# DLRM tower on one core: the layers moved half a group forward, table splits read from PSUM, weights and dense features loaded in parts

**Profiler page.** The page is one execution under the profiler, slowest core; times in us unless marked ns, Lnnn a source line. Parts: engine busy times, 40 slices in busy tenths (PEclk is TensorE's granted clock), DMA queues, the critical chain, the costliest instruction groups (busy, mean ns, idle before and its releaser), DMA issues.

```text
span 382.2 us, 13200 instructions
## 1 busy us (share of the span) xinstructions
PE 335.4 (88%) x6088; PEld 301.5 (79%) x6088; DVE 184.2 (48%) x90; ACT 124.8 (33%) x215; POOL 259.7 (68%) x275
## 2 busy tenths in 40 slices
PE   0788867686799899999799999999999999999995
PEld 0778757676788789889788898889888898888774
DVE  3899990337442297227532497227824396200000
ACT  2343441242223341334233341324222343324211
POOL 4877877777777777777777777777777777760200
PEclk9999995799899999999899999999999999999999
DMA  7766536944422445126421445125432533250400
GB/s 203 174 166 175 147 80 163 283 153 121 117 73 57 156 114 138 51 58 203 132 73 50 157 122 130 57 57 196 109 101 56 190 82 82 92 175 22 161 17 0
DMA packets 31460, 44.86 MB, mean 117 GB/s; under 512 B 17843, under 2 KB 23219, under 8 KB 31406
## 3 DMA queue, kind: packets, MB, share of 16 engines
q1 hardware_dynamic: 22038, 26.32, 22.9%
q0 software_dynamic: 8576, 17.44, 17.2%
q10 hardware_dynamic: 792, 0.26, 0.4%
HBM read 33.50 MB, written 10.49 MB: 115 GB/s over the span
## 4 chain that ended last, share of the span: by engine, by line
PE 56%; POOL 28%; issue 10%; DMA 3%; DVE 2%; ACT 1%; ACTq 0%; DVEq 0%
POOL rows L324 27%; PE look_ps L354 20%; PE mid_ps L392 10%; PE layer_ps L410 10%; PE layer_ps L419 7%; PE mid_ps L366 5%; PE layer_ps L407 3%; DVE match L523 2%; POOL extra L335 2%; DMA rows<-in_table,index 1%; DMA index<-in_index 1%; PE layer_ps L427 1%; ACT hidden L602 0%; ACT hidden L596 0%; ACTq L216 0%
## 5 line engine op out<-in xcount | busy, mean ns | idle before, releaser
L324 POOL DMA_INDIRECT rows<-in_table,index x256 | 248.2, 970 | 81.8 <-issue 75.0
L523 DVE TENSOR_TENSOR match<-look_ids,row_number_ps 125x2048 fp32r<-125x2048 int16 x76 | 172.6, 2286 | 141.5 <-PE look_ps L354 135.4
L354 PE MATMUL look_ps<-match,table_high 125*128 125x256 f32 x608 | 159.9, 299 | 19.3 <-DVE table_low L531 17.5
L354 PE MATMUL look_ps<-match,table_low 125*128 125x256 f32 x608 | 153.7, 289 | 0.0
L354 PEld LDWEIGHTS look_ps<-match,table_high 125*128 125x128 f32 x608 | 120.7, 198 | 24.0 <-issue 14.3
L354 PEld LDWEIGHTS look_ps<-match,table_low 125*128 125x128 f32 x608 | 120.8, 199 | 0.2 <-issue 0.2
L392 PEld LDWEIGHTS mid_ps<-turned 128*32 128x32 f32 x4096 | 46.3, 111 | 18.1 <-issue 14.5
L392 PE MATMUL mid_ps<-turned 128*32 128x27 f32 x4096 | 55.5, 197 | 4.9 <-ACT turned L580 1.5
L366 PE MATMUL mid_ps<-identity,rows 128*128 128x128 f32 x256 | 42.1, 289 | 16.6 <-DMA rows<-in_table,index 14.0
L565 ACT COPY turned<-look_ps 128x512 f32<-128x512 f32 (+1 forms) x40 | 31.8, 795 | 71.7 <-PE look_ps L354 71.7
L576 ACT COPY turned<-mid_ps 128x512 f32<-128x512 f32 x64 | 42.7, 673 | 26.2 <-PE mid_ps L366 25.8
(11 more groups left out here) (25 smaller groups left out, 52.1 us busy)
## 6 DMA issues: line engine op xcount, KB each, us to landing
scratch<-grams SPq DMA_DIRECT2D x8, 864.0 KB, 3.8
look_ids<-in_look_rows SPq DMA_DIRECT2D x40, 128.0 KB
rows<-in_table,index POOLq DMA_INDIRECT x256
scratch<-grams SPq DMA_DIRECT2D x8, 416.0 KB, 5.1
pairs<-scratch SPq DMA_DIRECT2D x88, 29.2 KB
grams<-in_table SPq DMA_DIRECT2D x4, 448.0 KB
pairs<-in_table SPq DMA_DIRECT2D x3, 448.0 KB
hidden<-in_table SPq DMA_DIRECT2D x3, 448.0 KB
```

Source lines behind the costliest of these rows:

```text
L324: pool.indirect_dma_start(out=rows[j % 2][:, at, :], out_offset=None, in_=tables[GATHERED[at]], in_offset=bass.IndirectOffsetOnAxis(ap=ind ...
L354: last = nc.tensor.matmul(look_ps[pair % 2][:, r % 2, :], part[0:table_rows, r, c, :], match[number % 2][0:table_rows, c, :], start=(c == ...
L523: nc.vector.tensor_tensor(match[number % 2][0:table_rows], look_ids[b][0:table_rows, r % 2].unsqueeze(1).broadcast_to(shape), row_number_p ...
```

**Timings so far.**

| what | value |
|---|---|
| time, median of 3 | 382.77 us |
| profiled execution | 384.17 us, span 382.2 us |
| TensorE busy | 335.4 us (88%) |
| VectorE, ScalarE, GpSimd busy | 184.2, 124.8, 259.7 us |
| TensorE busy in 60 to 95, 95 to 130, 130 to 165 us | 25.68, 32.12, 33.06 of 35 us |
| TensorE busy in 205 to 245, 245 to 285 us | 39.26, 38.83 of 40 us |
| TensorE's transposes waited for gathered rows | 14.0 us, 8 times; 2.1 us, once, after 184 us |
| granted TensorE clock in 60 to 95 us, and from 205 us on | 0.84, 1.00 |
| a pair load, from issue to landing | 2.2 us |

**Computes.**

```python
e = jnp.stack([tbl_0[ids[:, 0]], tbl_1[ids[:, 1]], ..., tbl_25[ids[:, 25]]], axis=1)   # 2048 x 26 x 128
combined = jnp.concatenate([dense_features[:, None, :], e], axis=1)
interactions = jnp.einsum('bnd,bmd->bnm', combined, combined)
interactions_flat = interactions[:, _TRIU_I, _TRIU_J]
z = jnp.concatenate([dense_features, interactions_flat], axis=1)
h = jnp.concatenate([z, r_dense_features], axis=1)          # 2048 x 607
h = jnp.maximum(h @ W_top1 + b_top1, 0.0)                    # 607 x 512
h = jnp.maximum(h @ W_top2 + b_top2, 0.0)                    # 512 x 256
y = h @ W_top3
```

**Change tried.** Three things are altered. The layers of group g-1 (before: of g-2) stand in the stretch of group g: layer 1 and 2 in its second half, among the last turns, and layer 3 at the start of the next stretch; the last group's order is laid out anew. The splits of the tables read the raw table from a copy in PSUM that ScalarE makes, in the banks of the layers. SyncE sends the weights and the dense features behind four successive grams of group 0, the dense features of group 1 on their own. The look of a step now stands ahead of its turn.

```diff
         mid_ps = [psum(f"mid_ps{b}", [P, BANK]) for b in range(3)]
-        layer_ps = [psum(f"layer_ps{b}", [P, 2, N]) for b in range(2)]
+        layer_ps = psum("layer_ps", [P, 2, 2, N])
         row_number_ps = psum("row_number_ps", [P, PARTS])
+        raw_ps = layer_ps[0:table_rows].rearrange("p h o n -> p (h o n)")
 
         first_index_in = sem("first_index_in")
...
@@ -229,7 +233,7 @@
             def load_raw(r):
                 b = r % RAWS
                 rows_of = tables[LOOKED[r]].rearrange("(p c) d -> p (c d)", c=PARTS)
-                after(sp, tables_split, r - RAWS + 1)
+                after(sp, raw_copied, r - RAWS + 1)
                 sp.dma_start(raw[b][0:SPREAD], rows_of[0:SPREAD]).then_inc(raw_in[b], 16)
                 sp.dma_start(raw[b][SPREAD:table_rows], rows_of[SPREAD:table_rows]).then_inc(raw_in[b], 16)
 
@@ -276,29 +280,32 @@
 
             sp.wait_ge(gram_done, 1)
             load_look_ids(2, 0)
-            sp.dma_start(dense[:, N:], dense_t[:, N:]).then_inc(dense_rest_in, 16)
             load_look_ids(2, 1)
             sp.dma_start(w1_dense_sum[:], w1_dense[:, 0, :]).then_inc(w1_dense_in, 16)
             sp.dma_start(w1_dense_second, w1_dense[:, 1, :]).then_inc(w1_dense_in, 16)
+            sp.wait_ge(gram_done, 2)
             load_look_ids(2, 2)
+            sp.dma_start(dense[:, N:2 * N], dense_t[:, N:2 * N]).then_inc(dense_second_in, 16)
             sp.dma_start(w1_pairs_sb[0:CHUNK_ROWS], w1_pairs).then_inc(weights_in, 16)
             sp.dma_start(b1_sb[:], b1).then_inc(weights_in, 16)
+            sp.wait_ge(gram_done, 3)
             sp.dma_start(w2_sb[:], w2).then_inc(weights_in, 16)
             sp.dma_start(b2_sb[:], b2).then_inc(weights_in, 16)
             sp.dma_start(w3_sb[:], w3).then_inc(weights_in, 16)
+            sp.wait_ge(gram_done, 4)
+            sp.dma_start(dense[:, 2 * N:], dense_t[:, 2 * N:]).then_inc(dense_rest_in, 16)
             for g in range(1, groups):
                 if g + 1 < groups:
                     load_look_ids(g + 1, 3)
                 repack(g - 1)
                 if g + 1 < groups:
                     load_look_ids(g + 1, 4)
-                if g >= 2 and g + 1 < groups:
+                if g >= 2:
                     store_y(g - 2)
                 if g + 2 < groups:
                     for q in range(AHEAD // 2):
                         load_look_ids(g + 2, q)
             repack(groups - 1)
-            store_y(groups - 3)
             store_y(groups - 2)
             store_y(groups - 1)
...
@@ -445,70 +452,73 @@
             turn(0, 7)
             pe.wait_ge(dense_in, 16)
             for g in range(1, groups - 1):
+                gram(g - 1, 0)
+                look(g, 6)
+                if g >= 2:
+                    layer3(g - 2)
+                turn(g, 0)
+                gram(g - 1, 1)
+                look(g, 7)
+                turn(g, 1)
+                gram(g - 1, 2)
+                look(g, 8)
+                turn(g, 2)
+                gram(g - 1, 3)
+                if g not in EXTRA:
+                    look(g, 9)
+                turn(g, 3)
+                look(g + 1, 0)
+                if g in EXTRA:
+                    turn_extra(g)
+                look(g + 1, 1)
+                turn(g, 4)
+                look(g + 1, 2)
+                look(g + 1, 3)
+                turn(g, 5)
+                look(g + 1, 4)
+                if g == 3:
+                    pe.wait_ge(dense_rest_in, 16)
                 if g == 2:
-                    pe.wait_ge(dense_rest_in, 16)
+                    pe.wait_ge(dense_second_in, 16)
+                if g == 1:
                     pe.wait_ge(weights_summed, 1)
                     pe.wait_ge(weights_in, WEIGHT_DMAS)
-                gram(g - 1, 0)
-                turn(g, 0)
-                look(g, 6)
-                if g >= 2:
-                    layer1(g - 2, 0)
-                    layer1(g - 2, 1)
-                gram(g - 1, 1)
-                turn(g, 1)
-                look(g, 7)
-                if g >= 2:
-                    layer1(g - 2, 2)
-                    layer1(g - 2, 3)
-                gram(g - 1, 2)
-                turn(g, 2)
-                look(g, 8)
-                if g >= 2:
-                    layer2(g - 2)
-                gram(g - 1, 3)
-                turn(g, 3)
-                if g in EXTRA:
-                    turn_extra(g)
-                else:
-                    look(g, 9)
-                if g >= 2:
-                    layer3(g - 2)
-                turn(g, 4)
-                look(g + 1, 0)
-                look(g + 1, 1)
-                turn(g, 5)
-                look(g + 1, 2)
+                layer1(g - 1, 0)
+                layer1(g - 1, 1)
                 turn(g, 6)
-                look(g + 1, 3)
+                layer1(g - 1, 2)
+                layer1(g - 1, 3)
+                look(g + 1, 5)
                 turn(g, 7)
-                look(g + 1, 4)
-                look(g + 1, 5)
+                layer2(g - 1)
 
             g = groups - 1
-            for k in range(STEPS):
+            gram(g - 1, 0)
+            look(g, 6)
+            layer3(g - 2)
+            turn(g, 0)
+            for k in range(1, STEPS):
                 gram(g - 1, k)
+                look(g, AHEAD + k)
                 turn(g, k)
-                look(g, AHEAD + k)
-            layer1(g - 2, 0)
-            layer1(g - 2, 1)
             gram(g, 0)
-            layer1(g - 2, 2)
-            gram(g, 1)
             turn(g, 4)
             turn(g, 5)
+            gram(g, 1)
+            layer1(g - 1, 0)
             turn(g, 6)
+            layer1(g - 1, 1)
             turn(g, 7)
-            layer1(g - 2, 3)
             gram(g, 2)
-            layer2(g - 2)
+            layer1(g - 1, 2)
             gram(g, 3)
-            layer3(g - 2)
-            for g in (groups - 2, groups - 1):
-                for o in range(L1):
-                    layer1(g, o)
-                layer2(g)
-                layer3(g)
+            layer1(g - 1, 3)
+            layer2(g - 1)
+            layer3(g - 1)
+            for o in range(L1):
+                layer1(g, o)
+            layer2(g)
+            layer3(g)
 
         @block.vector
         def _(dve):
...
             def split_low(r):
-                dve.wait_ge(tables_high, r + 1)
-                nc.vector.tensor_tensor(table_low[0:table_rows, r].rearrange("p c d -> p (c d)"), raw[r % RAWS],
+                dve.wait_ge(raw_copied, r + 1)
+                nc.vector.tensor_tensor(table_low[0:table_rows, r].rearrange("p c d -> p (c d)"), raw_ps,
                                         table_high[0:table_rows, r].bitcast(fp32).rearrange("p c d -> p (c d)"),
...
             def split_high(r):
                 act.wait_ge(raw_in[r % RAWS], 2 * 16 * (r // RAWS + 1))
                 nc.scalar.copy(table_high[0:table_rows, r].rearrange("p c d -> p (c d)"),
-                               raw[r % RAWS]).then_inc(tables_high, 1)
+                               raw[r % RAWS])
+
+            def copy_raw(r):
+
+                after(act, tables_split, r)
+                nc.scalar.copy(raw_ps, raw[r % RAWS]).then_inc(raw_copied, 1)
 
             def take_look(g, pair):
...
                                 index_t[:, COLUMNS:]).then_inc(index_in, 16)
-            for r in range(RAWS):
-                split_high(r)
+            split_high(0)
+            copy_raw(0)
+            split_high(1)
+            copy_raw(1)
+            split_high(2)
             for r in range(AHEAD):
                 if r % 2 == 1:
                     take_look(0, r // 2)
@@ -620,11 +640,14 @@
                 split_high(r + RAWS)
                 if r > 0:
                     take_turned(0, r - 1)
+                copy_raw(r + 2)
             split_high(9)
             take_extra(0)
             take_look(0, 3)
+            copy_raw(8)
             take_turned(0, 5)
             take_turned(0, 6)
+            copy_raw(9)
             take_look(0, 4)
             take_turned(0, 7)
             act.wait_ge(dense_in, 16)
...
             act.wait_ge(tables_split, LOOKS)
             for g in range(1, groups - 1):
+                if g >= 2:
+                    relu2(g - 2)
+                take_gram(g - 1, 0)
+                if g >= 2:
+                    copy_y(g - 2)
+                take_turned(g, 0)
+                take_gram(g - 1, 1)
+                take_look(g, 3)
+                take_turned(g, 1)
+                take_gram(g - 1, 2)
+                take_turned(g, 2)
+                take_gram(g - 1, 3)
+                if g in EXTRA:
+                    take_look(g, 4)
+                    take_turned(g, 3)
+                    take_extra(g)
+                else:
+                    take_look(g, 4)
+                    take_turned(g, 3)
+                take_look(g + 1, 0)
+                take_turned(g, 4)
+                if g == 1:
+                    act.wait_ge(dense_second_in, 16)
```

(93 more changed lines are left out.)

**Estimate beforehand.** TensorE was taken as full from about 184 us, so later idle time goes straight into the end. 382.8 plus some 50 us of waits for pairs minus 22 us given back made 411 us, range 398 to 422.

**After the run.** The edit cost 13.9% of the run time.

| kernel | median us | lowest to highest | ratio to before |
|---|---|---|---|
| before | 382.87 | 382.53 to 384.87 | 1 |
| changed | 438.13 | 433.29 to 440.35 | 1.139 (95% interval 1.129 to 1.149) |

The forecast had the side right (slower) and the time wrong: 411 us with a range of 398 to 422.

The account below looks back on a forecast made before the run.

Parts of the forecast that it names:

- the road against the distance: Last gram to layer 1: pairs need 18 to 19 us to land, work between about 13.5 us, so TensorE waits.
- the first three groups: Groups 1 to 3, one look missing ahead of layer 1: TensorE stands about 6.5 us in each.
- the waits of the later groups: Layer 1's waits for pairs: about 5 us in each of groups 4 to 6, then the last group's waits.
- the second last group: Behind group 6's last gram: a look, three transposes and two grams, some 7 us, so about 10 us of waiting.
- the last gram of all: At the end, layers of one group and not two cover the pairs' road: about 5 us more.
- what comes back, 22 us: Whole kernel: 14 us of gather waits plus up to 8 us for a tail with one group less of layers.
- the waits for gathered rows: TensorE before about 184 us: 14.0 us of waits given back by filled early gaps and freer GpSimd.
- a shorter tail: End of kernel: the tail has a group less of layers, giving back up to 8 us more.
- GpSimd did get ahead: Splits reading PSUM may no longer hold GpSimd; with group 0's layers filling early gaps, some 6 us in all.
- the clock: TensorE's clock may fall after each wait, costing a few us.

**Why the direction was right and the time was not.**

**Main cause.** The change puts layer 1 of a group in front of its input. The products of a group go from the last gram through a copy, a store to HBM and twelve loads, 17.5 us in the profile of one group; the change leaves 13.8 us of other work on TensorE in that time. TensorE works in program order and was nearly full before (39.26 of 40 us busy in 205 to 245 us), so the waits are added to the end: 38.5 us in all, and 19.2 us more of matmuls that run at the lower clock behind them. Four runs carry this. With the old order of the stretches and all else of the change kept the kernel took 378.2 us, not 438.1. With the new order kept, but layer 1 of six groups reading products that had landed a group earlier, it took 400.0 us. With the waits filled by spare matmuls, so that the clock mostly stayed up, it took 421.0 us. With layer 1 of six groups put 3.3 us of work later, it took 423.0 us, with 13.3 us less of waits.

**Right: the road against the distance.** The forecast read from the trace before a road of 18 to 19 us and 13.5 us of work behind the last gram, so that TensorE must wait for the pairs in every group. The trace after has 17.5 and 13.8 us, and a wait in each of the eight groups. In the first three groups, where a look is missing, the waits were 8.2, 6.4 and 6.6 us (about 6.5 each forecast).

**Mis-sized: the waits of the later groups.** In the next three groups about 5 us each were forecast and 2.8, 2.5 and 3.7 us came. The forecast had read the store of one group, where the pair loads began 6.3 us behind it; in these three they began 4.5, 5.1 and 5.7 us behind it, so the road was shorter. For the second last group some 10 us were forecast and 4.1 us came, the largest part of the error: the work behind group 6's last gram, reckoned at 7 us, lasted 12.3 us (379.6 to 391.9), because the next gram waited for ScalarE's copy (0.9 us) and TensorE stood 2.9 and 0.7 us within grams for no reason that the profile names. Behind the last gram of all 5 us were forecast and 4.1 us came. In all, the waits for pairs were forecast at some 50 us and measured 38.5 us.

**Failed: what comes back, 22 us.** The forecast took 14 us off for the waits for gathered rows and up to 8 us more for a shorter tail; idle time outside the waits for pairs fell by 1.5 us only. The waits for gathered rows (14.0 us) did go. GpSimd did get ahead: its 256 gathers took 946 ns each in the mean, 970 before, and with the old order of stretches its last one began 7 us earlier (334.05, before 341.27). But other idle time came in. Idle time of TensorE ahead of transposes fell from 16.6 to 1.3 us, ahead of grams it rose from 4.9 to 14.6 us, ahead of looks from 19.3 to 23.5 us. Of the 14.6 us, 4.7 us are waits for ScalarE's copies and 7.6 us have no releaser in the profile. One new term was in the diff and not in the sum: in the opening, the copy of the last raw table stands behind a ScalarE copy that waits for a turn, so that the last split began at 60.87 and not at 52.22 us and the first gram was done 4.8 us later. The 8 us for the tail were not there to be had: TensorE executes the same 6088 matmuls, so layers taken out of the tail gain only where they fill idle time elsewhere, and that was booked already as the 14 us. From the end of the last gram to the end of the span it took 29.6 us, 4.1 of them the wait, before 28.8 us.

**Failed: the clock, put down as "a few us" and left out of the sum.** TensorE's busy time rose from 335.4 to 354.6 us for the same 6088 matmuls. Behind a wait of 3.7 us, six matmuls of layer 1 took 2.56 us and the same six a little later 1.30 us, the lower and the higher of the two levels (1.2 and 2.4 GHz). The six behind the wait took 2.49 to 2.56 us in seven of the eight groups. Filling the waits gave 17 us back. The trace before had a hint of it: in 60 to 95 us, where TensorE waited for rows, its mean granted clock was 0.84. The Trainium skill, page "TensorE: Matmul & The Clock Gate", section "HAM oscillation — how this bites in real kernels", tells of a loop that waits for a DMA in every turn and pays for the warming each time; by that rule, this trace agrees in seven of its eight waits.

Against the sum of 411 us the three terms are +20.5 us (22 expected back, 1.5 came), +19.2 us (the clock) and -11.5 us (the waits), 28 us together; the time was 27 us over it. That the waits were over-forecast hid part of the two failed terms: the error would have been larger without it.

The first wait, of 8.2 us, holds a further cost of the change: the large transfer of dense features stands ahead of group 0's store, and the pair loads begin 10.5 us behind that store, 5.1 us with the transfer sent later (434.0 us in all, a gain near the scatter of the runs). With the old order of stretches, the splits and the parts gain 1.2%. What they do with the new order, where TensorE waits for pairs, no run shows, since none took them out of it.

What stays open: of the 22 us between the 400.0 us (older products) and the 378.2 us (old order), the two waits left there, of group 0 and at the very end, are 12.4 us, and TensorE's busy time is 3.8 us more (340.8 against 337.0). Some 6 us more of idle time lie ahead of grams (11.5 against 5.5), 3.6 us of them without a releaser, and no run took them apart.

**What to carry to other kernels.**

Before a consumer is moved forward, measure the whole road of its input in the trace, from the end of the last producer to the landing of the last load, and add up the work that will stand between in the new place: here 17.5 against 13.8 us told the direction. On a full TensorE a wait can cost more than its length, as the first matmuls behind it may run at half the clock; here 38.5 us of waits came with 19.2 us of slower matmuls. When waits go away in one place, look for the next limit before booking the gain: here 14 us of gather waits went, and 13.9 us of other idle time, ahead of grams and looks, came in. Work that is moved and not removed is a gain only where it fills idle time, and is to be counted once.

**What was not expected of the hardware.**

- Whether the clock falls is not told by the wait's length alone. Behind a wait of 2.8 us (ended at 252.28) the six matmuls took 1.30 us; behind one of 2.5 us (ended at 298.19) they took 2.49 us. Ahead of the first wait TensorE had run without idle time since 204.14 us, for 45 us; ahead of the second it had stood 0.8 us up to 282.23 us and then run for 13 us. Whether that tells the two apart, no run shows.
- GpSimd's issue of a gather took 0.95 us, but 1.63 to 1.99 us, eight times, beside splits whose two inputs lay in SBUF (one beside the first split, at 8.31 us, still took 0.95 us); with one input of the splits in PSUM no issue from 9 to 56 us took more than 0.96 us, and a split took the same 1.22 us. The Trainium skill, page "GPSIMD Engine Reference", section "Specifications", says that GpSimd's way into SBUF is shared with VectorE and that VectorE's instructions with two SBUF inputs contend for it; the trace agrees in these eight issues.
- A gram of 128 independent matmuls had a hole of 2.9 us in its middle, with "issue" as its only releaser, in the changed kernel (up to 386.95 us) and, at the same place in the program, with the older products (up to 352.14 us). It isn't explained.
